# Up-and-down filtered leaky ReLU: one up step of y and one rows step of p issued in turn, with a new order of the TensorE steps

## The chip, the cores and the metric

The kernel runs on one core of a Trainium2 chip. The metric is the device time of one execution in microseconds (us). The engines are TensorE (PE in the rows, its weight loads PEld), VectorE (DVE), ScalarE (ACT), GpSimd (POOL) and SyncE (SP), which here only issues DMAs.

## The reference

For x of shape (2, 512, 256, 256) in f32:

```
coord  = grid of linspace(-1, 1, 256) in x and in y
x      = x + sin(einsum('oc,chw->ohw', W, coord) + b[:, None, None])
out    = x + bias
out    = upfirdn(out, 2 * up_filter, up=2, down=1)      # 256x256 -> 512x512, 12 taps, along both axes
out    = leaky_relu(out, 0.2) * sqrt(2)
out    = upfirdn(out, down_filter, up=1, down=2)        # 512x512 -> 256x256, 12 taps, along both axes
```

Nothing mixes channels, so the work is 1024 independent images of 256x256 (512 channels, 2 in the batch).

## The kernel before, in words

**One image.** Image m = 2c + n is channel c of batch entry n. The two filters are band matrices, and each of the four filterings (up along rows and columns, down along rows and columns) is a set of TensorE products that also transposes. The names are those of the program's buffers:

- `f_sb`: the sine term and the bias of a channel, made for both images of a channel by the products of `sines` (into a y accumulator in PSUM) and copied to SBUF by `copy_f`.
- `x_sum` = `x_raw` + `f_sb`, on GpSimd, 128x512 an image.
- a (256x512) = up filter of `x_sum`, TensorE, `up_rows`, in `a_ps`; copied to `a_sb` by ScalarE (`copy_a0`, half 0) and VectorE (`copy_a1`, half 1).
- y (512x512) = up filter of a, TensorE, `up_cols`, four banks `y_ps0..3`, made in two pairs.
- leaky ReLU, one bank at a time: ScalarE makes `leak` = 0.2 sqrt(2) y, then VectorE makes `z` = max(sqrt(2) y, leak). `leaky` is the name on both engines.
- p (512x256) = down filter of z, TensorE, `down_rows`, in `p_ps0` and `p_ps1` (all of PSUM that p has: one image's worth); copied to `p_rows` by `copy_p` on VectorE.
- o (256x256) = down filter of p, TensorE, `down_cols`, again into `a_ps`; copied to `o_out` by ScalarE, stored by DMA.

A step (`step_of`) is a round of products over the four quarters in which each row half writes one bank; step 1 swaps the banks, so step 1 of a tile must wait until step 0 of the same tile is complete (`a_half`, `y_half`, `p_part`, `o_half`). A step of an up filter is 8 products, that is 16 passes of 132 to 138 columns. A step of a down filter is 16 products, that is 32 passes of 36 or 40 columns. An image has 2 steps of a, 4 of y, 8 half-size groups of p that are issued as four calls of 32 passes, and 2 steps of o. So there are six up steps and six down steps, 32 + 64 + 128 + 64 passes, and every second image the 8 passes of `sines`.

**Order.** Each engine has its own program, written out by hand; only semaphores tie them. Every engine's loop body is the two images of a channel (`slot(c, 0)` and `slot(c, 1)`), and TensorE's loop runs over channels 3 to 510. In slot m TensorE makes y of image m, p of image m-1 (from z of m-1), a of image m+1 and o of image m-2. Before the change the twelve steps alternate between up and down:

y pair 0 step 0, p, y pair 0 step 1, p, [sines], a step 0, p, a step 1, p, y pair 1 step 0, o step 0, y pair 1 step 1, o step 1.

`down_rows` has an early part (`late` = 0), which uses z banks 0 and 1, and a late part, which uses z banks 2 and 3. The waits that matter are these: `down_rows` early step 0 waits for z banks 0 and 1 of image m-1 and for the copies of the p before; late step 0 waits for z banks 2 and 3; `down_cols` step 0 writes the banks of a, so it waits for both copies of a of image m+1.

VectorE's slot is z 0, z 1, `copy_a1` (m+1), `copy_p` (m-1, two instructions), z 2, z 3. ScalarE's slot is `copy_o`, leak 0, leak 1, `copy_f`, `copy_a0`, leak 2, leak 3.

Of the kernel before, what the change touches and what calls it, by code (L numbers as in the profile page):

```python
# [6 lines left out]
def filtered_lrelu_kernel(nc, x, W, b, bias, up_filter, down_filter, out):  # L7
# [7 lines left out]
    P = 128  # L15
# [33 lines left out]
    with ctx:  # L49
# [70 lines left out]
        p_part = sem("p_part")  # L120
        p_made = sem("p_made")
        p_copied = sem("p_copied")
# [13 lines left out]
        def _(sp):  # L136
# [46 lines left out]
            for n in range(2):  # L183
                sp.wait_ge(x_summed, n + 1)
                load_x(1, n)

            def step(c, more_rows, more_x, stores=True):

                if more_rows:
                    sp.wait_ge(f_made, c + 2)  # L190
                    load_f_rows(c + 2)
                for n in range(2):
                    if more_x:

                        sp.wait_ge(x_summed, 2 * c + n + 3)
                        load_x(c + 2, n)
                    if stores:

                        sp.wait_ge(o_copied, 2 * c + n - 1)
                        store(c - 1, n)  # L200

            step(0, True, True, stores=False)
            with sp.Fori(1, C - 2) as c:
                step(c, True, True)
            step(C - 2, False, False)
# [42 lines left out]
        def _(act):  # L248
# [5 lines left out]
            def copy_f(c):  # L254

                act.wait_ge(f_made, c + 1)
                reached(act, x_summed, 2 * c)
                for t in range(HT):
                    last = nc.scalar.copy(f_sb[:, t, :], y_ps[2 + t][:, 0:WID])  # L259
                last.then_inc(f_copied, 1)  # L260

# [19 lines left out]
            def slot(c, n, a_next=True, f_next=True, y=True, o=True):  # L281
                m = 2 * c + n
                if o:
                    copy_o(m - 3, 1 - n, 16 * (c - 2 + n))
# [3 lines left out]
                if f_next and n == 0:  # L288
                    copy_f(c + 1)
                if a_next:  # L290
                    copy_a0(m + 1, 1 - n)
                if y:
                    leaky(m, 2)
                    leaky(m, 3)

            copy_f(0)
            copy_a0(0, 0)
            slot(0, 0, o=False)
            slot(0, 1, o=False)
            slot(1, 0, o=False)  # L300
            slot(1, 1)
            slot(2, 0)
            slot(2, 1)
            with act.Fori(3, C - 1) as c:
                slot(c, 0)
                slot(c, 1)
            slot(C - 1, 0, f_next=False)
            slot(C - 1, 1, a_next=False)
            slot(C, 0, a_next=False, f_next=False, y=False)
            slot(C, 1, a_next=False, y=False)  # L310
            copy_o(2 * C - 1, 1, 16 * (C - 1))

        @block.vector
        def _(dve):
# [75 lines left out]
            def copy_p(m, n):  # L390
# [3 lines left out]
                for o in range(2):  # L394
                    nc.vector.tensor_copy(p_rows[n][:, 2 * o:2 * o + 2, :], p_ps[o][:, :, :]).then_inc(p_copied, 1)  # L395

            def slot(c, n, a_next=True, y=True, p=True):
                m = 2 * c + n
                if y:
                    leaky(m, n, 0)  # L400
                    leaky(m, n, 1)
                if a_next:
                    copy_a1(m + 1, 1 - n)
                if p:
                    copy_p(m - 1, 1 - n)
                if y:
                    leaky(m, n, 2)
                    leaky(m, n, 3)

            copy_a1(0, 0)  # L410
            slot(0, 0, p=False)
            slot(0, 1)
            with dve.Fori(1, C - 1) as c:
                slot(c, 0)
                slot(c, 1)
            slot(C - 1, 0)
            slot(C - 1, 1, a_next=False)
# [3 lines left out]
        def _(pe):  # L421
# [21 lines left out]
            def sines(c):  # L443

                pe.wait_ge(f_rows_loaded, 32 * c + 32)
                reached(pe, z_done, 8 * c - 8)
                pe.sem_inc(steps_begun, 1)
                for t in range(HT):
                    row = slice(t * HALF, (t + 1) * HALF)
                    for half in range(2):  # L450
                        col = t * P + half * HALF
                        last = nc.tensor.matmul(y_ps[2 + t][half * HALF:(half + 1) * HALF, 0:WID],  # L452
# [4 lines left out]
            def up_rows(m, n, step):  # L457
                if step == 0:
                    pe.wait_ge(x_summed, m + 1)
                    reached(pe, o_copied, m - 3)  # L460
                    reached(pe, a0_copied, m)
                    reached(pe, a1_copied, m)
# [5 lines left out]
            def up_cols(m, n, pair, step, f_done=0):  # L468
                outs = y_ps[2 * pair:2 * pair + 2]
                if step == 0:  # L470
                    if pair == 0:
                        pe.wait_ge(a0_copied, m + 1)
# [110 lines left out]
```

## Time and profile before

| | |
|---|---|
| runs | 7000.62 us median of 3 (6998.41 to 7006.43) |
| profiled execution | 6993.4 us, of which its span is 6991.6 us |
| PE busy | 6483.0 us, 93% |
| PEld busy | 6084.8 us, 87% |
| DVE busy | 4605.4 us, 66% |
| ACT busy | 3673.9 us, 53% |
| POOL busy | 1286.7 us, 18% |
| PE instructions | 299008 matmuls |

Busy time of PE is the union of matmuls whose recorded duration (some 220 to 290 ns) is mostly latency, so it doesn't say how fast they follow each other. That is read from the starts in the timeline. "issue" as a releaser means that the profile shows nothing that the engine waited for; register instructions and semaphore waits of its own program fall under it.

### The profile page before, as it was taken

The numbers are of one execution on the slowest core, as the hardware profiler recorded it, in microseconds if no ns is written. First come the engines' busy times: TensorE is split into PE (matmuls) and PEld (weight loads), VectorE is DVE, ScalarE is ACT, GpSimd is POOL, SyncE is SP. The second block draws the span as 40 slices with busy tenths as digits, with TensorE's granted clock in tenths as the row PEclk, the third lists the DMA queues.
The fourth block names the chain that finished last, engine by engine and source line by source line (L and its number), as shares of the span: only waits on it lengthen the run. The fifth ranks groups of instructions, "written<-read, shape, count | busy, mean of one in ns | idle before, by whom it ended". The sixth has DMA issues, their size and how long they took to land.

```text
span 6991.6 us, 687072 instructions
## 1 busy us (share of the span) xinstructions
PE 6483.0 (93%) x299008; PEld 6084.8 (87%) x299008; DVE 4605.4 (66%) x7232; ACT 3673.9 (53%) x8200; POOL 1286.7 (18%) x1038
## 2 busy tenths in 40 slices
PE   5999999999999999999999999999999999999998
PEld 5888888888888888888888888888888888888888
DVE  5666666666666666666666666666666666666665
ACT  3555555555555555555555555555555555555554
POOL 1111111111111111111111111111111111111111
PEclk9999999999999999999999999999999999999999
DMA  2222222222222222222222222222222222222222
GB/s 64 79 79 79 78 79 79 79 79 79 79 79 79 79 79 79 79 79 79 79 79 79 79 79 79 79 79 79 79 79 79 79 79 79 79 79 79 79 79 70
DMA packets 568425, 546.87 MB, mean 78 GB/s; under 512 B 37968, under 2 KB 565328, under 8 KB 568400
## 3 DMA queue, kind: packets, MB, share of 16 engines
q1 hardware_dynamic: 568400, 546.47, 25.4%
q8 instruction: 23, 0.38, 0.0%
q14 instruction: 2, 0.02, 0.0%
HBM read 274.75 MB, written 271.58 MB: 78 GB/s over the span
## 4 chain that ended last, share of the span: by engine, by line
PE 93%; issue 7%; DVE 0%; ACT 0%; DMA 0%; SPq 0%; POOL 0%; DVEq 0%; ACTq 0%; POOLq 0%
PE a_ps L436 31%; PE y_ps L436 30%; PE p_ps L436 27%; PE y_ps L452 4%; DVE up_band L366 0%; DVE angle L345 0%; DVE angle L347 0%; DVE phase L337 0%; ACT trig L251 0%; DVE turns L341 0%; DVE turns L343 0%; DVE angle L349 0%; DVE down_band L368 0%; DMA bias_cols<-in_L_conv_bias_dram 0%; POOL x_sum L238 0%
## 5 line engine op out<-in xcount | busy, mean ns | idle before, releaser
L387 DVE SCALAR_TENSOR_TENSOR z<-y_ps,leak 128x512 f32<-128x512 f32 x4096 | 2639.8, 686 | 2064.8 <-ACT leak L272 2064.7
L272 ACT ACTIVATE leak<-y_ps 128x512 f32<-128x512 f32 x4096 | 2223.7, 595 | 2391.1 <-PE y_ps L436 2391.1
L436 PE MATMUL y_ps<-up_band,a_sb 64*64 64x138 f32 (+2 forms) x65536 | 2879.3, 284 | 203.2 <-issue 201.5
L436 PE MATMUL p_ps<-down_band,z 64*64 64x40 f32 (+1 forms) x131072 | 2692.9, 221 | 17.1 <-issue 16.4
L436 PEld LDWEIGHTS p_ps<-down_band,z 64*64 64x64 f32 x131072 | 2680.7, 135 | 18.7 <-issue 18.6
L238 POOL TENSOR_TENSOR x_sum<-x_raw,f_sb 128x512 f32<-128x512 f32 x1024 | 1280.1, 1270 | 5660.9 <-ACT f_sb L259 5659.1
L436 PEld LDWEIGHTS y_ps<-up_band,a_sb 64*64 64x64 f32 x65536 | 1959.8, 133 | 248.9 <-issue 248.8
L436 PEld LDWEIGHTS a_ps<-down_band,p_rows 64*64 64x64 f32 x65536 | 1272.8, 135 | 458.6 <-issue 458.6
L436 PE MATMUL a_ps<-down_band,p_rows 64*64 64x40 f32 (+1 forms) x65536 | 1361.1, 224 | 231.6 <-issue 230.3
L436 PE MATMUL a_ps<-up_band,x_sum 64*64 64x138 f32 (+2 forms) x32768 | 1436.1, 284 | 29.3 <-POOL x_sum L238 27.2
L395 DVE COPY p_rows<-p_ps 128x512 f32<-128x512 f32 x2048 | 1309.3, 681 | 10.8 <-PE p_ps L436 10.6
L436 PEld LDWEIGHTS a_ps<-up_band,x_sum 64*64 64x64 f32 x32768 | 977.4, 133 | 153.1 <-issue 150.3
L266 ACT COPY a_sb<-a_ps 128x512 f32<-128x512 f32 x1024 | 600.1, 586 | 869.5 <-PE a_ps L436 869.5
L380 DVE COPY a_sb<-a_ps 128x512 f32<-128x512 f32 x1024 | 708.2, 692 | 285.8 <-PE a_ps L436 249.5
L278 ACT COPY o_out<-a_ps 128x256 f32<-128x256 f32 x2048 | 672.7, 393 | 11.5 <-PE a_ps L436 11.5
L452 PE MATMUL y_ps<-f_rows 64*64 64x256 f32 x4096 | 340.4, 399 | 24.1 <-DVE up_band L370 24.1
L259 ACT COPY f_sb<-y_ps 128x256 f32<-128x256 f32 x1024 | 331.2, 375 | 2.0 <-PE y_ps L452 1.9
L452 PEld LDWEIGHTS y_ps<-f_rows 64*64 64x64 f32 x4096 | 121.8, 131 | 24.1 <-issue 24.1
L251 ACT ACT_TABLE_LOAD x4 | 5.1, 1283 | 40.9 <-DVE angle L349 40.9
L366 DVE SCALAR_TENSOR_TENSOR up_band<-up_ones,up_taps,up_band 128x268 f32<-128x268 f32 x11 | 5.5, 498 | 0.4
L337 DVE TENSOR_SCALAR phase<-coord,w_cols,b_cols 128x256 f32<-128x256 f32 x4 | 1.7, 428 | 6.1 <-ACT trig L251 6.0
L345 DVE SCALAR_TENSOR_TENSOR angle<-turns,phase 128x1024 f32<-128x1024 f32 x4 | 5.0, 1262 | 0.1
(25 smaller groups left out, 34.4 us busy)
## 6 DMA issues: line engine op xcount, KB each, us to landing
x_raw<-in_x_dram SPq DMA_DIRECT2D x1024, 256.0 KB, 2.7
out_dram<-o_out SPq DMA_DIRECT2D x1024, 256.0 KB, 2.2
f_rows<-trig_dram SPq DMA_DIRECT2D x1024, 6.0 KB
trig_dram<-trig SPq DMA_DIRECT2D x8, 256.0 KB, 2.4
trig_dram<-ones SPq DMA_DIRECT2D x4, 128.0 KB, 1.7
trig_dram<-bias_wide SPq DMA_DIRECT2D x4, 128.0 KB, 1.7
up_taps<-in_L_conv_up_filter_dram SPq DMA_DIRECT2D x1, 6.0 KB, 2.3
down_taps<-_L_conv_down_filter_dram SPq DMA_DIRECT2D x1, 6.0 KB, 2.4
```

What stands on the lines that cost most here:

```text
L238: nc.gpsimd.tensor_tensor(x_sum[n][:, :, :], x_raw[n][:, :, :], f_sb[:, :, :], ALU.add).then_inc(x_summed, 1)
L251: nc.scalar.activation(trig[:, bass.ds(t, 1), :, :].rearrange("p t q n -> p (t q) n"), angle[:, :, :], ACT.Sin).then_inc(trig_ready, 1)
L259: last = nc.scalar.copy(f_sb[:, t, :], y_ps[2 + t][:, 0:WID])
L266: nc.scalar.copy(a_sb[n][:, 0, :], a_ps[0][:, :]).then_inc(a0_copied, 1)
L272: nc.scalar.mul(leak[i % 2][:, :], y_ps[i][:, :], SLOPE * GAIN).then_inc(leak_done, 1)
L278: last = nc.scalar.copy(o_out[n][:, t, :], a_ps[t][:, 0:WID])
L366: nc.vector.scalar_tensor_tensor(up_band[:, :], up_diag, up_taps[:, tap:tap + 1], up_band[:, :], ALU.mult, ALU.add)
L380: nc.vector.tensor_copy(a_sb[n][:, 1, :], a_ps[1][:, :]).then_inc(a1_copied, 1)
L387: nc.vector.scalar_tensor_tensor(z[n][:, i, :], y_ps[i][:, :], GAIN, leak[i % 2][:, :], ALU.mult, ALU.max).then_inc(z_done, 1)
L395: nc.vector.tensor_copy(p_rows[n][:, 2 * o:2 * o + 2, :], p_ps[o][:, :, :]).then_inc(p_copied, 1)
L436: last = nc.tensor.matmul(outs[o][half * HALF:(half + 1) * HALF, lo:hi], data[row, where[k], col:col + HALF], band[row, start:start + hi - ...
L452: last = nc.tensor.matmul(y_ps[2 + t][half * HALF:(half + 1) * HALF, 0:WID], f_rows[row, col:col + HALF], f_rows[row, H:H + WID], start=Tr ...
```

## The change

Five things change.

1. `up_cols_down_rows` merges step 1 of a y pair with a rows step of p. Its `mixed_step` issues, for each half k of a: the 4 products of y for k, then 8 products of p; then follows, as a plain `step_of`, the second half of that p step. `y_made` is counted on the last product of y, in the middle of the mixed step. It is called twice an image: y pair 0 with p step 0, and y pair 1 with p step 1.
2. p is no longer made in an early and a late part. Its step 0 reads all four z banks of image m-1 and writes all of `p_ps`, so the first mixed step waits for all of z of image m-1 and for both copies of p of image m-2.
3. The order of TensorE's slot is new: a step 0, y pair 0 step 0, a step 1, mixed step (y pair 0, p step 0), o step 0, y pair 1 step 0, o step 1, [sines], mixed step (y pair 1, p step 1). `sines` moves to the slot of n = 1, works a channel further ahead and writes `y_ps0` and `y_ps1`, so it waits for z banks 0 and 1 of the same image.
4. The copies move: `copy_p` is split, half 0 to ScalarE (`copy_p0`), half 1 on VectorE (`copy_p1`), each at the end of its engine's slot, behind leaky 2 and 3. `copy_f` moves from ScalarE to VectorE. The copies of a move to the start of the slot, `copy_o` between leak 1 and leak 2.
5. SyncE loads `f_rows` a channel further ahead, at the end of its step. TensorE's loop starts at channel 2 instead of 3 and ends one channel earlier; it still holds two images. The number of passes is the same.

```diff
 @@ vector
-            def copy_p(m, n):
+            def copy_p1(m, n):
                 dve.wait_ge(p_made, m + 1)
                 reached(dve, o_made, m - 1)
-                for o in range(2):
-                    nc.vector.tensor_copy(p_rows[n][:, 2 * o:2 * o + 2, :], p_ps[o][:, :, :]).then_inc(p_copied, 1)
+                nc.vector.tensor_copy(p_rows[n][:, 2:4, :], p_ps[1][:, :, :]).then_inc(p1_copied, 1)
...
                 m = 2 * c + n
+                if a_next:
+                    copy_a1(m + 1, 1 - n)
                 if y:
                     leaky(m, n, 0)
                     leaky(m, n, 1)
-                if a_next:
-                    copy_a1(m + 1, 1 - n)
-                if p:
-                    copy_p(m - 1, 1 - n)
+                if f_next and n == 1:
+                    copy_f(c + 2)
                 if y:
                     leaky(m, n, 2)
                     leaky(m, n, 3)
+                if p:
+                    copy_p1(m - 1, 1 - n)
 @@ scalar
+            def copy_p0(m, n):
+                act.wait_ge(p_made, m + 1)
+                reached(act, o_made, m - 1)
+                nc.scalar.copy(p_rows[n][:, 0:2, :], p_ps[0][:, :, :]).then_inc(p0_copied, 1)
 @@ tensor
+            def mixed_step(y_outs, a_data, y_at, y_step, p_outs, z_data, p_step):
+                pe.sem_inc(steps_begun, 1)
+                for k in range(HT):
+                    for rows in range(2):
+                        o = rows ^ y_step
+                        row = slice(rows * HALF, (rows + 1) * HALF)
+                        lo, hi, start = UP_SPAN[k][rows]
+                        for half in range(2):
+                            col = (y_at + o) * P + half * HALF
+                            y_last = nc.tensor.matmul(y_outs[o][half * HALF:(half + 1) * HALF, lo:hi],
+                                                      a_data[row, k, col:col + HALF], up_band[row, start:start + hi - lo],
+                                                      start=y_step == 0 and k == 0, stop=y_step == 1 and k == HT - 1,
+                                                      skip_group_check=True)
+                    for j in (2 * k, 2 * k + 1):
+                        for rows in range(2):
+                            o = rows ^ p_step
+                            row = slice(rows * HALF, (rows + 1) * HALF)
+                            lo, hi, start = DN_SPAN[j][rows]
+                            for half in range(2):
+                                col = o * P + half * HALF
+                                p_last = nc.tensor.matmul(p_outs[o][half * HALF:(half + 1) * HALF, lo:hi],
+                                                          z_data[row, j, col:col + HALF],
+                                                          down_band[row, start:start + hi - lo],
+                                                          start=p_step == 0 and j == 0,
+                                                          stop=p_step == 1 and j == UT - 1, skip_group_check=True)
+                    if k == HT - 1:
+                        y_last.then_inc(y_made, 2)
+                return p_last
...
-            def down_rows(m, n, late, step):
-
+            def up_cols_down_rows(m, n, step):
+
+                pe.wait_ge(y_half, 2 * m + step + 1)
                 if step == 0:
-                    pe.wait_ge(z_done, 4 * m + 2 * late + 2)
-                    if not late:
-                        reached(pe, p_copied, 2 * m)
-                if step or late:
-                    pe.wait_ge(p_part, 3 * m + 2 * late + step)
+                    pe.wait_ge(z_done, 4 * m)
+                    reached(pe, p0_copied, m - 1)
+                    reached(pe, p1_copied, m - 1)
+                else:
+                    pe.wait_ge(p_half, m)
+                mixed_step(y_ps[2 * step:2 * step + 2], a_sb[n], 2 * step, 1,
+                           [p_ps[o][:, 0, :] for o in range(2)], z[1 - n], step)
+                step_of([p_ps[o][:, 1, :] for o in range(2)], z[1 - n], down_band, DN_SPAN, 2, range(UT), range(UT),
+                        step, False).then_inc(p_made if step else p_half, 1)
```

TensorE, image c, 1 in the loop, before: the first steps of the slot, around y pair 0 step 0 and the early p. The names are output<-band,data with their buffer numbers; 64x132 is the matmul's size, and x2 means two products.

```order
L436 MATMUL y_ps0<-up_band,a_sb1 64x132 [waits z_done,a0_copied,a1_copied]
L436 MATMUL y_ps0<-up_band,a_sb1 64x132
L436 MATMUL y_ps1<-up_band,a_sb1 64x138 x2
L436 MATMUL y_ps0<-up_band,a_sb1 64x138 x2
L436 MATMUL y_ps1<-up_band,a_sb1 64x134 x2
L436 MATMUL p_ps0<-down_band,z0 64x36 [waits z_done,p_copied]
L436 MATMUL p_ps0<-down_band,z0 64x36
L436 MATMUL p_ps1<-down_band,z0 64x40 x2
L436 MATMUL p_ps0<-down_band,z0 64x40 x2
L436 MATMUL p_ps1<-down_band,z0 64x40 x2
L436 MATMUL p_ps0<-down_band,z0 64x36 x2
```

The same image in the change: the end of a step 1 and the first mixed step.

```order
L445 MATMUL a_ps0<-up_band,x_sum0 64x134 x2
L528 ISA
L463 MATMUL y_ps1<-up_band,a_sb1 64x132 [waits p1_copied,p0_copied,y_half,z_done]
L463 MATMUL y_ps1<-up_band,a_sb1 64x132
L463 MATMUL y_ps0<-up_band,a_sb1 64x138 x2
L474 MATMUL p_ps0<-down_band,z0 64x36 x2
L474 MATMUL p_ps1<-down_band,z0 64x40 x2
L474 MATMUL p_ps0<-down_band,z0 64x40 x2
L474 MATMUL p_ps1<-down_band,z0 64x40 x2
L463 MATMUL y_ps1<-up_band,a_sb1 64x138 x2
L463 MATMUL y_ps0<-up_band,a_sb1 64x134 x2
```

The p products stand between the two halves of the y step, and the waits for all of z and for both copies of p stand ahead of the whole mixed step, so they now hold back the y products too.

VectorE, image c, 0 in the loop, before: from z bank 1 to z bank 3.

```order
L387 SCALAR_TENSOR_TENSOR z0<-y_ps1,leak1 128x512 [waits leak_done]
L378 REGISTER_ALU
L131 ISA [waits a_made]
L380 COPY a_sb1<-a_ps1 128x512 [waits y_made]
L131 REGISTER_ALU [waits p_made]
L395 COPY p_rows1<-p_ps0 128x512 [waits o_made]
L395 COPY p_rows1<-p_ps1 128x512
L384 REGISTER_ALU
L387 SCALAR_TENSOR_TENSOR z0<-y_ps2,leak0 128x512 [waits leak_done]
L384 REGISTER_ALU
L387 SCALAR_TENSOR_TENSOR z0<-y_ps3,leak1 128x512 [waits leak_done]
```

The same engine and image in the change: from z bank 1 to the copy of a.

```order
L383 SCALAR_TENSOR_TENSOR z0<-y_ps1,leak1 128x512 [waits leak_done]
L380 REGISTER_ALU
L383 SCALAR_TENSOR_TENSOR z0<-y_ps2,leak0 128x512 [waits leak_done]
L380 REGISTER_ALU
L383 SCALAR_TENSOR_TENSOR z0<-y_ps3,leak1 128x512 [waits leak_done]
L132 REGISTER_ALU [waits p_made]
L390 COPY p_rows1<-p_ps1 128x512 [waits o_made]
L374 REGISTER_ALU
L132 ISA [waits a_made]
L376 COPY a_sb0<-a_ps1 128x512 [waits y_made]
```

The copy of p moved from in front of z banks 2 and 3 to behind them, and is one instruction instead of two.

## Rows read from the trace of the kernel before

**Rows 1.** The page: busy time, and the chain that ended last.

```profile
PE 6483.0 (93%) x299008; PEld 6084.8 (87%) x299008; DVE 4605.4 (66%) x7232; ACT 3673.9 (53%) x8200; POOL 1286.7 (18%) x1038
PE 93%; issue 7%; DVE 0%; ACT 0%; DMA 0%; SPq 0%; POOL 0%; DVEq 0%; ACTq 0%; POOLq 0%
```

**Rows 2.** Windows, 203 to 6903 us, tile f_sb alone (copies counted).

```profile
203.00:6903.00 6700.00, 322.10 (x996) 1245.02 (x996) 1.00 0.26 79
```

**Rows 3.** Timeline of PE, one iteration: start us, us, line, operation, count, idle.

```profile
3500.49 0.69 PE L436 MATMUL y_ps<-up_band,a_sb 64*64 64x132 f32 x16 [0.36 <-issue]
3500.97 0.66 PE L436 MATMUL p_ps<-down_band,z 64*64 64x36 f32 x32
3501.44 0.69 PE L436 MATMUL y_ps<-up_band,a_sb 64*64 64x132 f32 x16
3501.92 0.66 PE L436 MATMUL p_ps<-down_band,z 64*64 64x36 f32 x32
3502.47 0.66 PE L452 MATMUL y_ps<-f_rows 64*64 64x256 f32 x8
3502.96 0.69 PE L436 MATMUL a_ps<-up_band,x_sum 64*64 64x132 f32 x16
...
3504.37 0.66 PE L436 MATMUL p_ps<-down_band,z 64*64 64x40 f32 x32
3504.80 0.71 PE L436 MATMUL y_ps<-up_band,a_sb 64*64 64x132 f32 x16
3505.74 0.67 PE L436 MATMUL a_ps<-down_band,p_rows 64*64 64x36 f32 x32 [0.23 <-issue]
3506.20 0.70 PE L436 MATMUL y_ps<-up_band,a_sb 64*64 64x132 f32 x16
3506.69 0.65 PE L436 MATMUL a_ps<-down_band,p_rows 64*64 64x36 f32 x32
3507.25 0.69 PE L436 MATMUL y_ps<-up_band,a_sb 64*64 64x132 f32 x16
...
3512.91 0.65 PE L436 MATMUL a_ps<-down_band,p_rows 64*64 64x36 f32 x32
3513.97 0.69 PE L436 MATMUL y_ps<-up_band,a_sb 64*64 64x132 f32 x16 [0.41 <-issue]
```

**Rows 4.** Timeline of ACT in the same iteration.

```profile
3502.26 1.09 ACT L272 ACTIVATE leak<-y_ps 128x512 f32<-128x512 f32 x2 [0.91 <-PE y_ps L436]
3506.96 1.09 ACT L272 ACTIVATE leak<-y_ps 128x512 f32<-128x512 f32 x2 [1.65 <-PE y_ps L436]
3507.93 0.66 ACT L278 COPY o_out<-a_ps 128x256 f32<-128x256 f32 x2
```

**Rows 5.** Timeline of DVE in the same iteration.

```profile
3502.98 1.29 DVE L387 SCALAR_TENSOR_TENSOR z<-y_ps,leak 128x512 f32<-128x512 f32 x2 [1.33 <-ACT leak L272]
3504.75 0.69 DVE L380 COPY a_sb<-a_ps 128x512 f32<-128x512 f32 x1 [0.48 <-PE a_ps L436]
3505.36 1.28 DVE L395 COPY p_rows<-p_ps 128x512 f32<-128x512 f32 x2
3507.59 1.29 DVE L387 SCALAR_TENSOR_TENSOR z<-y_ps,leak 128x512 f32<-128x512 f32 x2 [0.95 <-ACT leak L272]
```

**Rows 6.** Groups by line and form, whole span: busy us, mean ns.

```profile
L395 DVE COPY p_rows<-p_ps 128x512 f32<-128x512 f32 x2048 | 1309.3, 681 | 10.8 <-PE p_ps L436 10.6
L266 ACT COPY a_sb<-a_ps 128x512 f32<-128x512 f32 x1024 | 600.1, 586 | 869.5 <-PE a_ps L436 869.5
```

**Rows 7.** Timeline of PE in the first iterations; windows, whose third-last column is the clock.

```profile
69.52 0.69 PE L436 MATMUL y_ps<-up_band,a_sb 64*64 64x132 f32 x14 [1.75 <-issue]
74.82 0.30 PE L436 MATMUL p_ps<-down_band,z 64*64 64x40 f32 x2 [1.93 <-issue]
88.79 0.56 PE L436 MATMUL p_ps<-down_band,z 64*64 64x40 f32 x23 [2.99 <-issue]
60.00:76.00 16.00, 10.40 (x403) 9.40 (x405) 8.21 (x13) 6.25 (x13) 2.50 (x2) 1.00 0.14 37
76.00:80.00 4.00, 4.00 (x137) 3.85 (x132) 1.98 (x3) 0.90 (x3) 2.51 (x2) 0.57 0.19 60
90.00:94.00 4.00, 4.00 (x122) 3.70 (x121) 1.99 (x4) 1.63 (x4) 0.00 (x0) 0.58 0.03 8
```

More of the change, by code:

```diff
@@ L252, in _ @@
                                      ACT.Sin).then_inc(trig_ready, 1)
[L254 to L260, printed above, removed]
             def copy_a0(m, n):
@@ L287, in slot @@
                     leaky(m, 1)
-                if f_next and n == 0:
-                    copy_f(c + 1)
-                if a_next:
-                    copy_a0(m + 1, 1 - n)
+                if o:
+                    copy_o(m - 2, n, 16 * (c - 1))
                 if y:
@@ L451, in sines @@
                         col = t * P + half * HALF
-                        last = nc.tensor.matmul(y_ps[2 + t][half * HALF:(half + 1) * HALF, 0:WID],
+                        last = nc.tensor.matmul(y_ps[t][half * HALF:(half + 1) * HALF, 0:WID],
                                                 f_rows[row, col:col + HALF], f_rows[row, H:H + WID],
@@ L455, in sines, with up_rows @@
                 last.then_inc(f_made, 1)
-            def up_rows(m, n, step):
+            def up_rows(m, n, step, first=False):
                 if step == 0:
@@ L460, in up_rows @@
                     reached(pe, o_copied, m - 3)
[L461 to L462 removed]
+                    if first:
+                        reached(pe, a0_copied, m)
+                        reached(pe, a1_copied, m)
                     step_of(a_ps, x_sum[n], up_band, UP_SPAN, 0, range(HT), range(HT), 0, True).then_inc(a_half, 1)
@@ L492, in down_rows @@
+            def down_rows(m, n, step):
+                if step == 0:
+                    pe.wait_ge(z_done, 4 * m + 4)
+                    reached(pe, p0_copied, m)
+                    reached(pe, p1_copied, m)
+                else:
+                    pe.wait_ge(p_half, m + 1)
                 for pair in range(2):
                     last = step_of([p_ps[o][:, pair, :] for o in range(2)], z[n], down_band, DN_SPAN, 2 * pair,
-                                   range(UT), (2 * late, 2 * late + 1), step, pair == 0)
@@ L495, in down_rows, with down_cols @@
-                last.then_inc(p_made if late and step else p_part, 1)
-            def down_cols(m, n, step):
+                                   range(UT), range(UT), step, pair == 0)
+                last.then_inc(p_made if step else p_half, 1)
+            def down_cols(m, n, step, a_done=None):
                 if step == 0:
-                    pe.wait_ge(p_copied, 2 * m + 2)
+                    if a_done is not None:
+                        pe.wait_ge(a0_copied, a_done)
+                        pe.wait_ge(a1_copied, a_done)
+                    else:
+                        pe.wait_ge(p0_copied, m + 1)
+                        pe.wait_ge(p1_copied, m + 1)
+                        pe.wait_ge(o_copied, m)
```

136 lines of the change are left out of this document (71 added, 65 removed).

## The prediction

> **What bounds the kernel now.** I read the page first. TensorE is busy 93% of the span, and the chain that ended last is TensorE 93% and "issue" 7%, with nothing of any other engine in it [rows 1]. So the next questions are what one iteration takes and how its steps follow each other. The tile `f_sb` is copied twice an iteration, 996 times in 6700 us, so an iteration (two images) takes 6700 / 498 = 13.45 us [rows 2]. The timeline of PE then shows the steps [rows 3]. Look at the starts, not at the durations: a y step begins 0.48 us before the p step behind it (3500.49, 3500.97), and that begins 0.47 us before the next y step (3501.44). An up step is 16 passes on four quarters, four on each, so a pass of about 136 columns takes 0.12 us of its quarter. A down step is 32 passes, eight on each, so one takes 0.059 us, although its 40 columns would stream in 40/136 of 0.12 = 0.035 us. The rest must be the loading of the next weights. Twelve such steps are 5.7 us an image. What an iteration has beyond 2 x 5.7 and the 0.49 of `sines` stands at three places: twice an o step begins 0.94 us after the y step ahead of it instead of 0.48 (3504.80 to 3505.74), and at the branch the last o step takes 1.06 instead of 0.47 (3512.91 to 3513.97). The first is the wait for the copies of a: VectorE's copy ends at 3504.75 + 0.69 = 3505.44 [rows 5] and the o step starts 0.30 later. Nowhere does TensorE wait for z or for the copy of p. p's early part needs only z banks 0 and 1, its late part comes two steps after, and the copy of p is done before z 2 and 3.
>
> **The change, part by part.** The passes are the same, so the sum is about waits.
>
> *The mixed step itself.* It has 4 rounds of y passes and 8 of p passes on each quarter, in the order y y p p p p, twice. In the trace a pass after a y pass starts when that y pass has streamed (0.12 us, its own load hidden), and a pass after a p pass starts when its load is done (0.059). Both handovers are in the trace as step boundaries, y to p and p to y, and a pair of steps takes 0.48 + 0.47 = 0.95 us, or 0.92 (3504.37 to 3504.80 is 0.43) [rows 3]. So the order within does not matter if one load is hidden behind one pass: 0.95 us, as two separate steps, and 1.42 with the second half of p behind it. I cost the merging at nothing. [...]
>
> *Removed stalls.* The a steps stand first in the slot now, and the copies of a have the whole mixed step of 1.42 us to finish before o step 0 needs them. That gives back 2 x 0.46 us an iteration.
>
> *Added waits.* The first mixed step waits for z banks 2 and 3 of the image before, whose y was finished in the mixed step just before, and for `copy_p1` of p, which stands behind them on VectorE. Between the two mixed steps TensorE has only three up steps. I call S the start of a slot's second mixed step, M the start of the first one of the next slot, and add up what lies between them:
>
> - From the start of a plain y step to the leak of its banks: 3506.20 [rows 3] to 3506.96 [rows 4], 0.76 us. In the mixed step 4 rounds of p passes stand in between, 4 x 0.059 = 0.23. Together 0.99.
> - From the first leak to the end of the second z: 3506.96 to 3507.59 + 1.29 = 3508.88 [rows 4, 5], 1.92.
> - `copy_p1`: two copies take 1.28 [rows 5] and one 0.68 [rows 6], so each further one adds 0.60. ScalarE's `copy_p0` (0.59 each for this form [rows 6]) runs beside z and is done earlier, at about 0.99 + 1.09 + 0.6 = 2.7.
> - From the end of that copy to the first matmul. The trace has this only with two more semaphore instructions behind the wait, 0.30 (above). Bounds are 0 and 0.30. I take 0.10, since here the copy of p is the last of the four waits and nothing but the step's own counter follows.
>
> M - S = 3.61 us. TensorE by itself would be there after 1.42 + 0.07 + 3 x 0.48 = 2.93 in the slot without a branch (0.07 is what a boundary with several waits adds: 3501.92 to 3502.47 is 0.55 instead of 0.48 [rows 3]), so it stands still for 0.68 us. With the branch it is 1.42 + 0.59 + 1.44 = 3.45, and the four waits of the mixed step add 0.1 to 0.2, so the two ends meet; I add 0.04 there. The branch is thus hidden, but only under a new wait.
>
> From M to the next S, n = 0: mixed 1.42, boundary 0.07, o, y, o as in 3505.74 to 3507.25 = 1.50 [rows 3]. Sum 2.99. For n = 1 `sines` stands ahead of S and waits for z banks 0 and 1 of the same image, whose y was finished in the first mixed step. Its leak starts 3502.26 - 3501.44 = 0.82 after a plain step of pair 0 [rows 3, 4], so 1.05; the second z ends 3502.98 + 1.29 - 3502.26 = 2.01 later [rows 4, 5]. With 0.10 for the wake it is 3.16, against 2.99 for TensorE, or 3.07 if the shorter 1.92 holds. I take 3.10. Then `sines` adds 0.49 (3502.47 to 3502.96), so S is at 3.59.
>
> Iteration: 2 x 3.61 + 0.04 + 2.99 + 3.59 = 13.84 us, against 13.45: +0.39. The stalls of a (0.92) and most of the branch (0.59) no longer show, and the waits for z and p take more than their place.
>
> *Others.* ScalarE's `copy_o` comes ahead of leak 2. The o step ends some 0.1 after S, the copy takes 0.66 [rows 4], so it is done by about 0.9, just ahead of the 0.99 at which y is ready: nothing, or 0.1 if it is late. What is late next behind it is z 2 and with it the same chain. `copy_f` on VectorE starts after z 1 and has until 0.99 + 0.6 after S; two small copies fit. If that cover goes, they too delay z 2. `x_sum` gets its `f_sb` most of a slot before its user, and SyncE's `f_rows` loads, x loads and stores all have over a slot of slack, so I cost them at nothing. Of the first and last channels, which run unrolled and with TensorE idle for 1 to 3 us at a time [rows 7], there is one fewer at the start and one more at the end: nothing.
>
> **Sum.** 508 iterations x 0.39 = 198 us on the span of 6991.6, that is 7190; the execution's own time is 1.8 us above its span, and the median of the runs 7.2 above the profiled one. So 7199, rounded to 7200 us.
>
> **Rivals.**
>
> - *The chain is shorter than TensorE's own work* (the stalls of a go, nothing comes for them). Then a slot is 2 x 1.42 + 1.44 + 1.50 + 0.14 = 5.92, an iteration 2 x 5.92 + 0.49 + 0.55 = 12.88, and the time 7000 - 508 x 0.57 = 6710 us. It decides once M - S is under 2.93. Against it: every term of 3.61 is a row, and two z operations and a copy on VectorE alone are 1.9. Chance 0.03.
> [...]
> - *The clock falls.* TensorE now stands still 0.7 us in a slot. [...] The new stalls are under half of the harmless one; under 0.01.
>
> **How the numbers follow.** The likeliest case holds 0.76. Its own range comes from the three wakes (0 to 0.30 each, not all at one end), the 0.1 of `copy_o` and the 0.09 between the two readings of z: 13.6 to 14.15 us, 7075 to 7355. Both signs don't hold most of the chance, so the range is that one with a little of its neighbours: 7060 to 7370 us. A measurement of this kernel tells about 0.2% (14 us) from no change. Faster is 0.12 (both fast rivals), the same 0.03 (between the likeliest and the second), slower 0.85.
>
> **What would show it.** In the profile after, PE should be idle once a slot ahead of the mixed step's first y product, for about 0.6 us in one of the two slots and little in the one with the branch, and the releaser should be VectorE's `copy_p1`; ahead of `sines` a small wait for z. The chain that ended last should hold DVE and ACT, where before it held none. O steps should follow their predecessors with no 0.94. The mixed step's first product should lie 0.95 us before the second half of p. If that is 0.75, the second rival is right. The prediction is wrong if M - S isn't near 3.6: then the wake, or the leak and z behind a mixed step, differ from the plain ones.

## The result, and the profile after

The changed kernel takes 7104.34 us (median of 4 runs, 7103.53 to 7105.35), the kernel before 7001.11 us beside it. The ratio is 1.0147, 95% interval 1.0129 to 1.0164: slower, by 103 us. The forecast was 7200 us, with 7060 to 7370 as its range, so the time lies in the range and the slowdown is half of the 200 us that were forecast.

The page of the changed kernel, busy time and the chain that ended last:

```profile
PE 6462.2 (91%) x299008; PEld 6071.1 (85%) x299008; DVE 4331.8 (61%) x7232; ACT 3979.8 (56%) x8200; POOL 1312.5 (18%) x1038
PE 71%; issue 14%; ACT 8%; DVE 6%; ACTq 0%; DVEq 0%; DMA 0%; SPq 0%; POOL 0%; POOLq 0%
```

TensorE has the same number of matmuls and lost 2 points of its share, which says little. The chain says it: it was TensorE and "issue" alone [rows 1], and now 14% of it is on ScalarE and VectorE. Tile `f_sb` alone, 200 to 6950 us (copies on DVE counted):

```profile
200.00:6950.00 6750.00, 372.68 (x986) 1257.61 (x986) 1.00 0.25 77
```

6750 / 493 = 13.69 us an iteration (13.697 from one `sines` to the next in the trace) against 13.454 [rows 2]; times 508 the difference is 123 us. The span grew by 110, so the first and last channels take 13 us less. The timeline of PE, one iteration of the changed kernel. L463 and L474 are the two loops of the mixed step, so one mixed step shows as five or six rows.

```profile
3499.61 0.47 PE L463 MATMUL y_ps<-up_band,a_sb 64*64 64x132 f32 x8 [0.73 <-DVE p_rows L390]
...
3500.53 0.68 PE L445 MATMUL p_ps<-down_band,z 64*64 64x36 f32 x32
3501.00 0.68 PE L445 MATMUL a_ps<-down_band,p_rows 64*64 64x36 f32 x32
3501.47 0.71 PE L445 MATMUL y_ps<-up_band,a_sb 64*64 64x132 f32 x16
3501.96 0.66 PE L445 MATMUL a_ps<-down_band,p_rows 64*64 64x36 f32 x32
3502.74 0.66 PE L492 MATMUL y_ps<-f_rows 64*64 64x256 f32 x8
3503.19 0.45 PE L463 MATMUL y_ps<-up_band,a_sb 64*64 64x132 f32 x8
...
3506.03 0.73 PE L445 MATMUL a_ps<-up_band,x_sum 64*64 64x132 f32 x16
3506.77 0.47 PE L463 MATMUL y_ps<-up_band,a_sb 64*64 64x132 f32 x8
...
3508.15 0.68 PE L445 MATMUL a_ps<-down_band,p_rows 64*64 64x36 f32 x32
3508.62 0.70 PE L445 MATMUL y_ps<-up_band,a_sb 64*64 64x132 f32 x16
3509.11 0.66 PE L445 MATMUL a_ps<-down_band,p_rows 64*64 64x36 f32 x32
3509.55 0.48 PE L463 MATMUL y_ps<-up_band,a_sb 64*64 64x132 f32 x8
...
3511.89 0.69 PE L445 MATMUL a_ps<-up_band,x_sum 64*64 64x132 f32 x16
3513.31 0.47 PE L463 MATMUL y_ps<-up_band,a_sb 64*64 64x132 f32 x8 [0.73 <-DVE p_rows L390]
```

The two gaps of 0.94 ahead of an o step [rows 3] are gone: a whole call of the mixed step, from 3506.77 to the o step at 3508.15, takes 1.38 us and nothing waits behind it. The second half of p begins 0.92 us after the mixed step's first product (3499.61 to 3500.53), near the forecast 0.95 and far from the 0.75 of the second rival. In place of the gaps stands 3511.89 to 3513.31, 1.42 us for a step of 0.46, released by VectorE's copy of p, as forecast. The other slot hides most of the wait under the branch, but not all: 3506.03 to 3506.77 is 0.74, 0.28 more than a step. The z wait of `sines` is 3501.96 to 3502.74, 0.78 for an o step of 0.47.

The chain from the second mixed step (S = 3509.55) to the first of the next slot (M = 3513.31), on ACT and DVE of the changed kernel:

```profile
3509.90 0.65 ACT L272 COPY o_out<-a_ps 128x256 f32<-128x256 f32 x2 [0.98 <-PE a_ps L445]
3510.53 1.09 ACT L266 ACTIVATE leak<-y_ps 128x512 f32<-128x512 f32 x2
3511.16 1.29 DVE L383 SCALAR_TENSOR_TENSOR z<-y_ps,leak 128x512 f32<-128x512 f32 x2 [1.33 <-ACT leak L266]
3512.37 0.68 DVE L390 COPY p_rows<-p_ps 128x512 f32<-128x512 f32 x1
```

The same copy in the slot with the branch, which ends at 3506.67, ahead of M = 3506.77:

```profile
3505.99 0.68 DVE L390 COPY p_rows<-p_ps 128x512 f32<-128x512 f32 x1
```

In the slot without a branch leak starts 0.98 after S (forecast 0.99), z 3 ends at 3512.45, 1.92 later (1.92), the copy of p ends at 3513.05 (0.60), and TensorE starts 0.26 behind it (0.10); this last piece is the wake. The copy of o ends at 3510.55, as leak starts, the tie that was forecast.

### The profile page after: what moved, and what is told of

It reads as the page before. It is cut to its first block, busy times and chain, and to the rows that moved or that the text cites. A ratio compares the mean times of both kernels' runs of the same rounds, so it can differ in the third digit from the quotient of the medians.

```text
span 7101.7 us, 672278 instructions
## 1 busy us (share of the span) xinstructions
PE 6462.2 (91%) x299008; PEld 6071.1 (85%) x299008; DVE 4331.8 (61%) x7232; ACT 3979.8 (56%) x8200; POOL 1312.5 (18%) x1038
## 4 chain that ended last, share of the span: by engine, by line
PE 71%; issue 14%; ACT 8%; DVE 6%; ACTq 0%; DVEq 0%; DMA 0%; SPq 0%; POOL 0%; POOLq 0%
PE a_ps L445 23%; PE y_ps L463 13%; PE p_ps L445 10%; PE y_ps L445 10%; PE p_ps L474 10%; DVE p_rows L390 5%; PE y_ps L492 5%; ACT leak L266 4%; ACT o_out L272 3%; DVE z L383 1%; ACTq L132 0%; DVEq L132 0%; DVE up_band L362 0%; DVE angle L341 0%; DVE angle L343 0%
## 5 line engine op out<-in xcount | busy, mean ns | idle before, releaser
L463 PE MATMUL y_ps<-up_band,a_sb 64*64 64x132 f32 x32736 | 1893.8, 290 | 380.8 <-DVE p_rows L390 374.3
L474 PE MATMUL p_ps<-down_band,z 64*64 64x36 f32 x65472 | 1742.7, 216 | 2.6 <-issue 2.6
L474 PEld LDWEIGHTS p_ps<-down_band,z 64*64 64x64 f32 x65472 | 1729.7, 134 | 3.9 <-issue 3.9
L463 PEld LDWEIGHTS y_ps<-up_band,a_sb 64*64 64x64 f32 x32736 | 1074.1, 134 | 643.7 <-issue 607.6
L445 PE MATMUL y_ps<-up_band,a_sb 64*64 64x138 f32 (+2 forms) x32800 | 1449.6, 279 | 1.7 <-issue 1.2
L445 PE MATMUL p_ps<-down_band,z 64*64 64x40 f32 (+1 forms) x65600 | 1406.0, 225 | 4.8 <-issue 2.6
L445 PEld LDWEIGHTS a_ps<-up_band,x_sum 64*64 64x64 f32 x32768 | 1087.2, 132 | 231.2 <-issue 195.9
L445 PEld LDWEIGHTS p_ps<-down_band,z 64*64 64x64 f32 x65600 | 1226.3, 135 | 5.2 <-issue 5.2
L445 PEld LDWEIGHTS y_ps<-up_band,a_sb 64*64 64x64 f32 x32800 | 1052.4, 133 | 2.8 <-issue 2.8
L390 DVE COPY p_rows<-p_ps 128x512 f32<-128x512 f32 x1024 | 696.9, 681 | 6.7 <-PE p_ps L445 6.6
L397 DVE COPY f_sb<-y_ps 128x256 f32<-128x256 f32 x1024 | 387.1, 419 | 496.2 <-PE y_ps L492 493.5
L279 ACT COPY p_rows<-p_ps 128x512 f32<-128x512 f32 x1024 | 607.8, 594 | 3.3 <-PE p_ps L445 3.3
```

The lines of the kernel that those rows point to most:

```text
L279: nc.scalar.copy(p_rows[n][:, 0:2, :], p_ps[0][:, :, :]).then_inc(p0_copied, 1)
L390: nc.vector.tensor_copy(p_rows[n][:, 2:4, :], p_ps[1][:, :, :]).then_inc(p1_copied, 1)
L445: last = nc.tensor.matmul(outs[o][half * HALF:(half + 1) * HALF, lo:hi], data[row, where[k], col:col + HALF], band[row, start:start + hi - ...
L463: y_last = nc.tensor.matmul(y_outs[o][half * HALF:(half + 1) * HALF, lo:hi], a_data[row, k, col:col + HALF], up_band[row, start:start + hi ...
L474: p_last = nc.tensor.matmul(p_outs[o][half * HALF:(half + 1) * HALF, lo:hi], z_data[row, j, col:col + HALF], down_band[row, start:start + ...
```

## The experiments

Times are medians; "before" was 7001 to 7003 us on the same chips. The iteration is the mean distance in the trace from one `sines` to the next.

| run | iteration us | time us | ratio to before (95%) |
|---|---|---|---|
| changed kernel | 13.70 | 7104 | 1.0147 (1.0129 to 1.0164) |
| 1 unmerged, same waits | 13.38 | 6942 | 0.9918 (0.9902 to 0.9935) |
| 2 both copies of p on ScalarE | 13.10 | 6801 | 0.9716 (0.9700 to 0.9732) |
| 3 mixed in finer turns | 19.58 | 10097 | 1.4420 (1.4396 to 1.4444) |
| 4 unmerged, late waits | 12.57 | 6534 | 0.9334 (0.9318 to 0.9349) |
| 5 as 4, copies of p on ScalarE | 12.32 | 6413 | 0.9159 (0.9146 to 0.9171) |
| 6 copy of p ahead of z 2, 3 | 13.87 | 7187 | 1.0263 (1.0247 to 1.0278) |
| 7 copy of p made twice | 14.89 | 7706 | one run |
| 8 as 5, second call merged | 12.40 | 6443 | 0.9200 (0.9185 to 0.9214) |

### 1. The merging alone undone

```diff
-                mixed_step(y_ps[2 * step:2 * step + 2], a_sb[n], 2 * step, 1,
-                           [p_ps[o][:, 0, :] for o in range(2)], z[1 - n], step)
+                step_of(y_ps[2 * step:2 * step + 2], a_sb[n], up_band, UP_SPAN, 2 * step, range(HT), range(HT), 1,
+                        True).then_inc(y_made, 2)
+                step_of([p_ps[o][:, 0, :] for o in range(2)], z[1 - n], down_band, DN_SPAN, 0, range(UT), range(UT),
+                        step, True)
```

> The changed kernel with the merging alone undone: step 1 of y is issued whole, then the p step whole, with the same waits ahead of both. Theory 1 (merging hides no weight load; it only delays y by the 4 p rounds, 0.20 to 0.23 us): the 16 passes of y and 64 of p still take 1.38 us together, and the chain from the second call to the first call of the next slot shrinks from 3.76 to 3.55 us in one slot and from 3.58 to 3.45 in the slot with the branch, where TensorE's own work then ends last; the way from the first call to the second shrinks from 3.58 to 3.38 for n = 1 and stays 2.78 for n = 0. Iteration 13.2 us instead of 13.70, time 6840 us. Theory 2 (merging hides p's loads): the two steps take 0.1 to 0.2 longer than merged, iteration 13.7 or more, time 7100 us or more.

6942.21 us, 102 above the expected 6840. PE of the unmerged kernel:

```profile
3500.59 0.69 PE L445 MATMUL y_ps<-up_band,a_sb 64*64 64x132 f32 x16 [0.64 <-DVE p_rows L390]
3501.08 1.12 PE L445 MATMUL p_ps<-down_band,z 64*64 64x36 f32 x64
3501.98 0.68 PE L445 MATMUL a_ps<-down_band,p_rows 64*64 64x36 f32 x32
```

The two steps take 3500.59 to 3501.98, 1.39 us, as the merged call's 1.38. So merging bought TensorE nothing, and it cost 162 us, because y was ready later on a path that everything waits for: leak starts 0.88 and 0.73 us after the second call's start, where it was 0.98 and 0.96. Theory 2 falls. The way from the first call to the second was as expected (2.78 and 3.35 us). From the second to the next first it was 3.67 and 3.58 instead of 3.55 and 3.45: y is now ready before the copy of o is done, so leak 2 waits for that copy, which the forecast had at a tie, and in the slot with the branch the three up steps take longer (1.77 us, 1.63 in run 2; last section).

### 2. Both copies of p on ScalarE

```diff
 # scalar, copy_p0
                 nc.scalar.copy(p_rows[n][:, 0:2, :], p_ps[0][:, :, :]).then_inc(p0_copied, 1)
+                nc.scalar.copy(p_rows[n][:, 2:4, :], p_ps[1][:, :, :]).then_inc(p1_copied, 1)
 # vector, slot
-                if p:
-                    copy_p1(m - 1, 1 - n)
```

> The changed kernel with both copies of p on ScalarE, behind leak 3; VectorE's chain ends with z 3. Theory 1 (the way leak, z, copy of p sets the slot): the copies end at 0.97 + 1.09 + 2 x 0.6 = 3.25 us after the start of the second mixed step instead of 3.49, so the idle time ahead of the first mixed step shrinks by 0.24 in the slot without the branch and by 0.13 at most in the other; iteration 13.3 us, time 6910 us. Rival (the first mixed step waits for z 3 or for something of its own program, not for the copy): no change, 7104 us. If ScalarE becomes late with the copy of a: slower than 7104.

6801.27 us, 109 below the expected 6910: the gain is larger. ACT and PE of this kernel, with its second mixed step at 3503.30:

```profile
3504.28 1.09 ACT L266 ACTIVATE leak<-y_ps 128x512 f32<-128x512 f32 x2
3505.25 0.59 ACT L279 COPY p_rows<-p_ps 128x512 f32<-128x512 f32 x1
3505.72 0.62 ACT L280 COPY p_rows<-p_ps 128x512 f32<-128x512 f32 x1
```

```profile
3503.30 0.48 PE L462 MATMUL y_ps<-up_band,a_sb 64*64 64x132 f32 x8
...
3506.59 0.47 PE L462 MATMUL y_ps<-up_band,a_sb 64*64 64x132 f32 x8 [0.27 <-ACT p_rows L280]
```

The copies follow each other every 0.47 us, not 0.6, so the second ends 3.04 us after the second call starts, and M - S is 3.29 instead of 3.76. In the slot with the branch it is 3.44 (3510.17 to 3513.61) instead of 3.58, and the copies have ended there by 3513.17. So in the changed kernel the first mixed step does wait for the copy of p, and in the slot with the branch that wait was still worth 0.14 us.

### 3. Finer turns

```diff
                         for half in range(2):
...
                             y_last = nc.tensor.matmul(y_outs[o][half * HALF:(half + 1) * HALF, lo:hi],
...
-                    for j in (2 * k, 2 * k + 1):
-                        for rows in range(2):
-                            o = rows ^ p_step
-                            row = slice(rows * HALF, (rows + 1) * HALF)
-                            lo, hi, start = DN_SPAN[j][rows]
-                            for half in range(2):
+                            for j in (2 * k, 2 * k + 1):
+                                o = rows ^ p_step
+                                lo, hi, start = DN_SPAN[j][rows]
                                 col = o * P + half * HALF
                                 p_last = nc.tensor.matmul(p_outs[o][half * HALF:(half + 1) * HALF, lo:hi],
...
```

> The changed kernel with the mixed step in finer turns: one product of y, two of p, on the same quarter, and so on through the four quarters, instead of four and eight. Theory 1 (a quarter takes the sum of its passes, one load ahead): the mixed step still takes about 0.94 us, y is ready at most 0.1 us later, iteration 13.6 to 13.9 us, time 7050 to 7200 us. [...]
10096.61 us, the third possibility and worse than it said. PE at the start of its first mixed step, and where the second half of p begins:

```profile
3501.90 0.41 PE L463 MATMUL y_ps<-up_band,a_sb 64*64 64x132 f32 x2
3502.15 0.19 PE L471 MATMUL p_ps<-down_band,z 64*64 64x36 f32 x1
3502.16 0.32 PE L463 MATMUL y_ps<-up_band,a_sb 64*64 64x132 f32 x1
3502.18 0.34 PE L471 MATMUL p_ps<-down_band,z 64*64 64x36 f32 x3
3502.32 0.27 PE L463 MATMUL y_ps<-up_band,a_sb 64*64 64x132 f32 x1
3502.43 0.19 PE L471 MATMUL p_ps<-down_band,z 64*64 64x36 f32 x1
3502.44 0.33 PE L463 MATMUL y_ps<-up_band,a_sb 64*64 64x138 f32 x1
```

```profile
3504.18 0.26 PE L445 MATMUL p_ps<-down_band,z 64*64 64x36 f32 x3
```

The same 48 passes take 2.28 us (3501.90 to 3504.18), against 0.92 in the changed kernel. The four mixed steps of an iteration thus account for 5.4 of the 5.9 us by which it is longer. There are eight groups (one product of y and two of p, six passes on one quarter), and y's second pass comes every 0.29 us (3502.32, 3502.61 and so on). Of the next group only the first y pass gets ahead: it starts at 3502.16, before three p passes of the group in front of it (3502.18 and on), and its second comes at 3502.32, behind the last of them. The first y pass of the third group, whose quarter the step hasn't used so far, starts only at 3502.44. So six passes in a row on one quarter leave the other three nearly idle. By the recorded starts the groups follow each other in the order of the program, but 3502.16 ahead of 3502.18 isn't that order. So my statement that the order within a step doesn't matter holds only as long as neighbouring products rotate over the quarters.

### 4. The waits behind y

```diff
                 pe.wait_ge(y_half, 2 * m + step + 1)
+                step_of(y_ps[2 * step:2 * step + 2], a_sb[n], up_band, UP_SPAN, 2 * step, range(HT), range(HT), 1,
+                        True).then_inc(y_made, 2)
                 if step == 0:
                     pe.wait_ge(z_done, 4 * m)
                     reached(pe, p0_copied, m - 1)
                     reached(pe, p1_copied, m - 1)
                 else:
                     pe.wait_ge(p_half, m)
-                mixed_step(y_ps[2 * step:2 * step + 2], a_sb[n], 2 * step, 1,
-                           [p_ps[o][:, 0, :] for o in range(2)], z[1 - n], step)
+                step_of([p_ps[o][:, 0, :] for o in range(2)], z[1 - n], down_band, DN_SPAN, 0, range(UT), range(UT),
+                        step, True)
```

> As the kernel with the merging undone, and the waits for z and for the copies of p stand behind step 1 of y, ahead of the p step only. Theory 1: from the second y step 1 to the p step of the next slot VectorE needs 0.76 + 1.92 + 0.60 + 0.15 = 3.4 us and TensorE has 1.40 + 3 x 0.46 + 0.48 = 3.3 us of its own work in between, so the waits all but vanish and TensorE bounds the iteration: 12.4 to 12.7 us, time 6450 to 6600 us, faster than the kernel before (7001). Rival (new order costs TensorE time apart from those waits, or y's products behind p are slower unmerged): 13.2 us or more, 6840 us or more.

6534.06 us, as expected. PE of this kernel across the place of the wait:

```profile
3509.47 0.71 PE L445 MATMUL y_ps<-up_band,a_sb 64*64 64x132 f32 x16
...
3512.27 0.70 PE L445 MATMUL y_ps<-up_band,a_sb 64*64 64x132 f32 x16
3513.14 1.14 PE L445 MATMUL p_ps<-down_band,z 64*64 64x36 f32 x64 [0.17 <-issue]
```

From the second y step 1 to the p step is still 3.67 us, as in run 1. But an up step of y now runs in it, so TensorE loses 0.41 instead of 0.87 in this slot, and y's next leak starts earlier too. A y step needs nothing of z or p. It waited for them only because the merged step can't begin before all that both of its halves need.

### 5. The same with both copies of p on ScalarE

The edits of runs 2 and 4 together.

> The kernel with the merging undone and late waits, and both copies of p on ScalarE. Theory 1: its last wait, 0.41 us ahead of the p step in the slot without a branch, was for VectorE's copy of p; on ScalarE the two copies end 3.07 us after the start of the second y step 1, plus 0.26, against 3.28 us of TensorE's own work, so some 0.35 us an iteration go: 12.2 us, time 6350 to 6390 us. Rival (the wait was for z, or ScalarE is late with the copies of a and with leaks of the next image): 12.5 us or more, 6500 us or more.

6413.19 us (6405.52 to 6416.02), 0.25 us an iteration less than run 4, where 0.35 was expected. PE across the same place:

```profile
3503.62 0.70 PE L444 MATMUL a_ps<-up_band,x_sum 64*64 64x132 f32 x16
3504.08 0.70 PE L444 MATMUL y_ps<-up_band,a_sb 64*64 64x132 f32 x16
3504.54 1.11 PE L444 MATMUL p_ps<-down_band,z 64*64 64x36 f32 x62
```

The step takes 0.46 us, so this wait is gone altogether (0.41 less). Of the missing 0.16, 0.13 shows in the slot with the branch: from its second y step 1 to that of the next slot it is 6.15 us (3507.45 to 3513.60), in run 4 6.03 (3503.44 to 3509.47). Up steps are slower there (last section). This kernel is 8.4% faster than the one before and 9.7% faster than the change.

### 6. The copy of p in its old place

```diff
                 if f_next and n == 1:
                     copy_f(c + 2)
+                if p:
+                    copy_p1(m - 1, 1 - n)
                 if y:
                     leaky(m, n, 2)
                     leaky(m, n, 3)
-                if p:
-                    copy_p1(m - 1, 1 - n)
```

> The changed kernel with VectorE's copy of p ahead of z 2 and z 3, where both copies stood before the change. Theory 1 (three VectorE operations in series after a late y and a late p set the slot, in whatever order): p is made 1.6 us after the start of the second mixed step, the copy ends at 2.4, z 3 at 3.55, and TensorE starts at 3.65 to 3.8 instead of 3.58 and 3.76; iteration 13.6 to 13.9 us, time 7050 to 7200 us. Rival (the place of the copy behind z 3 is what costs): 0.3 to 0.6 us a slot go, 6500 to 6800 us.

7187.16 us, within the expected range: M - S is 3.74 and 3.77 us, against 3.76 and 3.58. It isn't the place of the copy but three VectorE operations in series, on a y and a p that both come late. Of the 0.19 us more in the slot with the branch only 0.05 is in the chain (z 3 ends 3.53 after the second call starts, the copy of p in the changed kernel 3.48); 0.14 is the wake (see the point on it in the next section).

### 7. One more copy on the chain

```diff
+        spare = sb("spare", [P, 2, H])
...
+                nc.vector.tensor_copy(spare[:, :, :], p_ps[1][:, :, :])
                 nc.vector.tensor_copy(p_rows[n][:, 2:4, :], p_ps[1][:, :, :]).then_inc(p1_copied, 1)
```

> The changed kernel with one more VectorE copy of p_ps1, into a spare tile, ahead of the real one. Theory 1 (the chain leak, z, copy of p sets every slot): each slot grows by the 0.60 us of the copy, iteration 14.9 us, time 7700 us. If only the slot without a branch is set by it: 14.3 us, 7400 us. If VectorE's 61% of busy time means that it has room: 7104 us.

7705.96 us, iteration 14.89: 1.19 us, that is 0.60 in each slot. Waits from 200 to 6200 us (total us, times, longest):

```profile
PE y_ps L465 <- DVE p_rows L392: 777.3, 806, 1.3
```

806 waits in 403 iterations: both slots, where the changed kernel showed the wait in one. VectorE was at 61% and had no room where it counted. The slot with the branch shows the whole 0.60 as well, so its end too was set by the copy already, as run 2 has it.

### 8. The second call merged again

```diff
 # as run 5, but for step == 1
                     pe.wait_ge(p_half, m)
+                    mixed_step(y_ps[2 * step:2 * step + 2], a_sb[n], 2 * step, 1,
+                               [p_ps[o][:, 0, :] for o in range(2)], z[1 - n], step)
```

> As the kernel with late waits and both copies of p on ScalarE, but its second call (y pair 1 with p step 1) merged again; this merging forces no wait to stand earlier. Theory 1: the merged step takes the same time on TensorE, and y is ready 0.2 us later, of which the slot without a branch shows 0.1 to 0.2 and the other less: 0.1 to 0.3 us an iteration slower than unmerged, 50 to 150 us. Theory 2 (merging helps TensorE where no wait is in the way): 0.1 to 0.4 us an iteration faster than unmerged.

6442.91 us, 30 us above run 5, iteration 0.08 us longer. The only wait that moves ahead of y here is that for TensorE's own p step 0, done 1.4 us or more before, and merging is still no gain. The loss is below the expected 50 to 150 us. From the start of the second call leak begins 0.15 us later than in run 5 in the slot without a branch (1.02, 0.87: unmerged, leak 2 waits for the copy of o) and 0.24 later in the other (0.96, 0.72), and the iteration loses 0.04 in each. What hides the rest was not followed up.

## Why the prediction was right, point by point

**The sign and the mechanism were right, the sizes of some terms were not.** Each term, forecast against measured in the changed kernel:

| term | forecast us | measured us |
|---|---|---|
| mixed step with the second half of p | 1.42 (merging at nothing) | 1.38, unmerged 1.39 |
| M - S, slot without a branch | 3.61 | 3.76 |
| M - S, slot with the branch | 3.65 | 3.58 |
| M to S, n = 0 | 2.99 | 2.78 |
| M to S, n = 1, with `sines` | 3.59 | 3.58 |
| iteration | 13.84 | 13.70 |

- *The mixed step costs and gives nothing on TensorE*: shown by run 1. Its real price was in the chain, as "4 x 0.059 = 0.23" had it. Run 1 puts it at 162 us, more than the 103 us by which the change is slower. Without it, the new order would have been a gain of 0.8% (ratio 0.9918).
- *The passes and their loads*: shown by the trace of the kernel before. An image has 144 products in the program and each `sines` 4, so 149504 in all; the page has twice as many matmuls, 299008, and as many loads, each 64*64. The starts from 200 to 6900 us, taken as going round the four quarters, have these medians. A y pass starts 0.115 us after the y pass before it on its quarter (0.12 in the forecast), its load 0.002 after that one. A p pass starts 0.058 after the p pass before it (0.059), its load 0.030 after that one and 0.028 ahead of its own pass. Only the second p pass behind a y step has its load 0.002 after the pass before it, and it starts 0.032 after that pass at 36 columns and 0.035 at 40, the 0.035 that the forecast had for streaming. So what a later p pass takes beyond that goes with the later start of its load. The loads of the four quarters do run side by side: four start from 3501.061 to 3501.084, each recorded with 0.135 us. A p pass is recorded with 0.22 us, far beyond the next start on its quarter.
- *The stalls of a go*: shown by the timeline.
- *The new wait for `copy_p1`, once a slot*: shown by runs 2 and 7, in both directions, and by the releaser in the row. *The wait of `sines` for z*: by the trace alone, where z ends at 3502.59 and `sines` starts at 3502.74.
- *The wake* was mis-sized in one slot: 0.10 was taken, and it is 0.26 ahead of M = 3513.31, but 0.10 ahead of M = 3506.77. The forecast had assumed that the copy's wait is the last of the four. The wait instructions in the trace show that it is so in one slot only. Ahead of 3513.31 the wait for the two copies stands first; it ends behind the copy, at 3513.14, the instruction with the waits for y and z follows at 3513.20, and then the matmul. Ahead of 3506.77 the waits for y and z come first (3506.34, 3506.44), that for the copies comes last and holds until 3506.71. `kernel.py` has the same order in both slots, the built program doesn't. Run 7 shows the same two wakes (0.25 and 0.10). In run 6 z ends last instead of the copy, so in the slot with the branch the wait that ends last is no longer the last one, and the wake there is 0.24. No run changed the order of the waits.
- *M to S for n = 0* was mis-sized, by 0.21. I had charged 0.07 for the boundary between p and o, and read o, y, o as 1.50, of which 0.09 was the boundary with three waits at the slot's end. Neither is there: mixed to o 1.38 and o to mixed 1.40 (3508.15 to 3509.55). With 0.15 too little for the wake and 0.07 too much in the slot with the branch, the forecast iteration was 0.14 too long, which is 70 of the 96 us. So the errors of the terms had both signs and partly cancelled, and that the total came this near owes something to luck.
- *First and last channels at nothing*: off by 13 us. 508 iterations leave 157 us of the span before and 144 after. And I added 7 us for how the runs stood to the profiled one, which here is 1.
- *Rivals.* Too short a chain: excluded by run 7. Hidden loads: excluded by runs 1 and 8, and finer turns make the change 42% slower. Costly switches: no, the mixed step is as long as the two plain ones. The clock: the window from 200 to 6950 us shows 1.00. The stall that the forecast calls harmless is the 1.75 us one, in a window at 1.00 [rows 7].

What the forecast didn't weigh is which part of the change was to blame. Runs 1, 4 and 5 do: merging costs 162 us by delaying y, and another 408 us by tying y's step to p's waits. What is left of the change then (run 4) is 467 us faster than the kernel before. No run separates the order of the steps from the moved copies in that.

## What to carry to other kernels

A merged step starts when the last input of either half is there, and here it delivered y later than an unmerged one: the leak behind the second call starts 0.98 and 0.96 us after it, unmerged 0.88 and 0.73 (run 1). Merge only where both halves' inputs are ready anyway and no one waits for the results, and only if a row shows that one half's issue hides under the other's. Here the 0.059 us of a p pass and the 0.12 of a y pass just added up: 1.38 us merged, 1.39 unmerged (run 1). When a copy on an engine with 61% busy time releases the bottleneck engine, count the operations in series from the last product to that copy, and move one of them to a neighbour that is done earlier. If several waits stand ahead of one instruction, see that the one that ends last stands last in the built program: here that is the difference between a wake of 0.26 and one of 0.10, seen in the traces and not tested by an edit. If products share an array in parts, let neighbouring products go to different parts (run 3: 0.92 us in rotation, 2.28 without).

## What the runs showed of the hardware that was not expected

- The price of the order among the quarters: 48 passes in 0.92 us in rotation, 2.28 us with six passes in a row on one quarter (run 3).
- The wake depends on the place of the wait: 0.10 us if the wait that ends last is the last ahead of the matmul, 0.24 to 0.26 if an instruction with other waits follows it (changed kernel, runs 6 and 7).
- After the loop's branch, up steps can run slower for a while. In run 5 the steps from 3509.26 to 3511.26 are four up steps in 2.00 us, where the same four of the other slot (3502.67 to 3504.54) take 1.87. The rows there show a step's products reaching into the next one's:

```profile
3509.26 0.75 PE L444 MATMUL a_ps<-up_band,x_sum 64*64 64x132 f32 x14 [0.23 <-issue]
3509.75 0.31 PE L444 MATMUL y_ps<-up_band,a_sb 64*64 64x132 f32 x2
3509.85 0.28 PE L444 MATMUL a_ps<-up_band,x_sum 64*64 64x134 f32 x2
3509.86 0.61 PE L444 MATMUL y_ps<-up_band,a_sb 64*64 64x132 f32 x12
```

  The first two matmuls of y stand ahead of the last two of a here, which reads as if the quarters were out of step with each other. Run 4's first up step behind the branch lasts 0.49 (3505.30 to 3505.79), the changed kernel's 0.56 (3505.01 to 3505.57). Why they differ stays open.
- Two ScalarE copies of 128x512 from PSUM start 0.47 us apart, though one shows 0.59 to 0.62 us (run 2). VectorE's are 0.60 apart at 0.68.
